# Closing graph layers: features as TensorE's stationary operand, the matrix as the moving one, 512 targets at a time

**Profile.** How to read it: one execution, slowest core, us unless ns; L and a number is a source line. 1 busy time by engine, 2 the same in 40 slices (tenths; PEclk the granted TensorE clock), 3 DMA queues, 4 the chain that set the end, 5 groups by cost and what they waited for, 6 DMA issues and landing times. The chain is left out here.

```text
span 1789.5 us, 33673 instructions
## 1 busy us (share of the span) xinstructions
PE 1306.9 (73%) x9845; PEld 1062.5 (59%) x9852; DVE 1477.5 (83%) x3346; ACT 852.4 (48%) x1693; POOL 1011.4 (57%) x1116
## 2 busy tenths in 40 slices
PE   1354626777877877777777777777877776688987
PEld 1112205666666666666666666666666654278977
DVE  6567765799999999999999999999999988745545
ACT  3775643454455544555555555555445543213630
POOL 1164347777777777777777777777777730000000
PEclk8687865699899999999999999999999998989989
DMA  4265666656566656666666656666655633800000
GB/s 106 12 235 219 243 260 171 174 174 177 175 175 175 177 174 180 175 175 175 175 177 175 176 174 177 174 175 177 174 169 169 178 95 108 361 1 2 2 2 19
DMA packets 95068, 277.85 MB, mean 155 GB/s; under 512 B 33482, under 2 KB 37551, under 8 KB 90214
## 3 DMA queue, kind: packets, MB, share of 16 engines
q0 software_dynamic: 56128, 164.32, 33.9%
q1 hardware_dynamic: 34642, 110.32, 16.4%
q10 hardware_dynamic: 4128, 1.05, 0.4%
HBM read 191.45 MB, written 84.18 MB: 154 GB/s over the span
## 5 line engine op out<-in xcount | busy, mean ns | idle before, releaser
L863 POOL DMA_INDIRECT att_ring<-message_table,l_msg_col x856 | 915.3, 1069 | 278.2 <-issue 254.5
L896 PE MATMUL att_part<-att_val,att_oh 128*128 128x265 f32 x1712 | 489.5, 433 | 187.8 <-ACT att_oh L1008 156.8
L896 PEld LDWEIGHTS att_part<-att_val,att_oh 128*128 128x128 f32 x1712 | 339.6, 209 | 280.1 <-ACT att_oh L1008 203.2
L961 ACT CAST att_windows<-att_cnt 128x500 f32 x400 | 229.6, 574 | 570.2 <-PE att_cnt L916 556.4
L1083 DVE TENSOR_TENSOR att_val<-att_ring,att_ex 128x1056 f32<-128x1056 f32 x214 | 267.4, 1249 | 0.9
L886 PE MATMUL att_xd<-l_node,att_ohT 128*128 x1712 | 245.6, 289 | 30.7 <-issue 24.9
L886 PEld LDWEIGHTS att_xd<-l_node,att_ohT 128*128 128x128 f32 x1712 | 218.9, 200 | 37.9 <-issue 37.9
L916 PE MATMUL att_cnt<-att_cell_h,att_lane_h 128*128 128x100 bf16 x1600 | 217.6, 268 | 0.0
L1072 DVE TENSOR_TENSOR g_sums<-g_sums,att_part 128x265 f32 x428 | 181.1, 423 | 34.5 <-PE att_part L896 20.1
L916 PEld LDWEIGHTS att_cnt<-att_cell_h,att_lane_h 128*128 128x128 bf16 x1600 | 143.7, 116 | 31.6 <-issue 5.9
L1008 ACT CAST att_oh<-att_oh 128x512 f32<-128x512 bf16 x214 | 141.2, 661 | 8.1 <-PE att_part L896 8.1
(11 more groups left out here) (354 smaller groups left out, 1802.1 us busy)
## 6 DMA issues: line engine op xcount, KB each, us to landing
matrix<-att_windows SPq DMA_DIRECT2D x80, 525.0 KB
message_table<-tab_row SPq DMA_DIRECT2D x25, 1476.0 KB, 7.2
tail_matrix<-matrix SPq DMA_DIRECT2D x8, 1950.0 KB, 17.0
att_ring<-message_table,l_msg_col POOLq DMA_INDIRECT x856, 3.2
tail_matrix<-matrix SPq DMA_DIRECT2D x2, 1975.0 KB, 27.2
att_brk<-breaks SPq DMA_DIRECT2D x27, 64.5 KB
rows<-prep_f SPq DMA_DIRECT2D x2, 816.0 KB
prep_w<-in_L_gnn_rel_weight ACTq DMA_DIRECT2D x2, 512.0 KB, 6.9
```

Of the source, the lines that this page charges most:

```text
L863: pool.indirect_dma_start(out=ring[:, t % RING, j, :], out_offset=None, in_=g.msg_dram[:, :], in_offset=bass.IndirectOffsetOnAxis(ap=g.msg ...
L896: m = pe.matmul(part[j][:, 0:OUTC], oh32[:, p % 2, 2 * j + h, :], val[:, p % 2, 2 * j + h, :], start=(h == 0), stop=(h == 1))
L961: act.copy(windows[:, bass.ds(at, BANKW)], cnt[r % 2][:, 0:BANKW]).then_inc(evacuated, 1)
```

**Old kernel.**

- Median of 3 runs: 1795.3 us (1794.57 to 1804.35)
- The profiled execution: 1791.35 us, span 1789.5 us
- Mean granted TensorE clock: 0.901
- Busy, share of span: PE 73%, PEld 59%, DVE 83%, ACT 48%, POOL 57%
- Setup, 0 to about 262 us: message table stored as 25 transfers of 1,476 KB
- Attention, about 262 to 1506 us: 
- Closing stage, about 1506 to 1789 us: matrix loads until about 1563 us, first layer's products from 1571 us

**Reference program.**

```python
def reference(x, src, dst, edge_type_8, rel_weight, attn_vec, rel_emb, W1, b1, W2, b2):
    x = layernorm(x + hyperbolic_attention(x, rel_weight, attn_vec, src, dst, edge_type_8))
    # layer 1: symmetric degree norm, times W1
    h = x * norm_out[:, None] @ W1
    x = layernorm(x + segment_sum(h[src], dst) * norm_in[:, None] + b1)
    # layer 2: the other direction (sums at src), times W2
    w = deg_inv_sqrt[src] * deg_inv_sqrt[dst]
    x = layernorm(x + relu(segment_sum(x[dst] * w[:, None], src) @ W2 + b2))
    # layer 3: means
    x = layernorm(x + segment_sum((x / out_deg[:, None])[src], dst) / in_deg[:, None])
    return x
```

**Modification.** In the three closing layers the features become the weights (128 columns, two parts of 64) and the matrix streams, up to 512 targets in one matmul. Sums then come out transposed, `[part and feature, target]`, so VectorE's merge and TensorE's turn of the sums fall away: ScalarE copies them, and a matmul with W stacked twice (for the last layer with two stacked identities) adds the parts and turns them back. The first two chunks of the outer layers are taken together, source chunk by source chunk, as features come. In the middle layer the blocks are turned in another order, so that a chunk's four stand side by side. The clearing of `x` and of the matrix's padding leaves VectorE; `x` is stored by tiles in the setup and comes back in one transfer, instead of row by row between the matrix's parts.

In the setup, the constants' block is gone and its work moved into `prepare`; six of fifteen comparisons move from ScalarE to VectorE; two weight inputs are transposed on the host; the ring has six rows, ScalarE takes three of four copies instead of three of five, and its roots for a batch come behind the next batch's first square. The clearing of `g.sums` moves from GpSimd in the setup to VectorE in the attention.

```diff
@@ prepare
-            pool.memset(g.sums_flat[:], 0.0).then_inc(sums_cleared, 1)
...
-                act.dma_start(w32[k * D:(k + 1) * D].rearrange("i (r h o) -> i r h o", r=R, h=H),
-                              rel_weight.rearrange("r h i o -> i r h o")).then_inc(w_loaded, 16)
+                act.dma_start(w32[k * D:(k + 1) * D], rel_weight.rearrange("i r h o -> i (r h o)")).then_inc(w_loaded, 16)
...
-            for c in range(CC):
+            for c in range(BY_SIGN):   # BY_SIGN = 9, CC = 15
                 a(act.activation(junk[:], start1[0:CI, :], ACT.Sign, bias=beside[:, c:c + 1], scale=-1.0, accum_out=signs[:, c:c + 1]))
...
+            for c in range(BY_SIGN, CC):
+                v(dve.tensor_scalar(junk2[:], start1[0:CI, :], number1[:, c:c + 1], 0.0, ALU.is_le, ALU.add, accum_out=signs[:, c:c + 1]))
...
+            sp.dma_start(g.x_dram[:, :], g.x[:].rearrange("p t d -> p (t d)")).then_inc(stored, 16)
@@ tables
-    ROWS = 4
+    ROWS = 6
-    COPIES = (1, 3)
+    COPIES = (1,)
-    by_vector = lambda hf: hf % 5 in COPIES
+    by_vector = lambda hf: hf % 4 in COPIES
...
+            def roots(k):
+                n, q = last_of(k) - k * BATCH + 1, k % 2
+                act.wait_ge(m2_ready, k + 1)
+                act.activation(u_nrm[:, q, 1, 0:n], m2[:, q, 0:n], ACT.Sqrt).then_inc(root, 1)
+                act.wait_ge(root, k + 1)
+                act.activation(th[:, q, 0:n], u_nrm[:, q, 1, 0:n], ACT.Tanh, scale=0.1).then_inc(tanh_done, 1)
...
                 act.activation(sq[:, hf % 2], pm[hf % 3][:], ACT.Square).then_inc(squared, 1)
+                if hf % 2 == 0 and k >= 1 and i == k * BATCH:
+                    roots(k - 1)
@@ attention
+                if t == 2:
+                    dve.memset(g.sums_flat[:], 0.0).then_inc(cleared, 1)
@@ graph_layers
-        blocks = [(i, j) for i in range(NT) for j in range(NT)]
+        blocks = [(i, j) for c in range(QUADS) for j in range(NT) for i in range(4 * c, min(4 * c + 4, NT))]
...
-                    sp.wait_ge(cleared, 1)
-                    sp.dma_start(x[:, 0:FULL, :], g.x_in[0:FULL * P, :].rearrange("(t p) d -> p t d", p=P)).then_inc(x_loaded, 16)
-                    sp.dma_start(x[0:REST, FULL, :], g.x_in[FULL * P:N, :]).then_inc(x_loaded, 16)
+                    sp.dma_start(x[:].rearrange("p t d -> p (t d)"), g.x_dram[:, :]).then_inc(x_loaded, 16)
...
+            def bank_free(q):
+                if q.no >= 3:
+                    pe.wait_ge(rT_ready, q.no - 2)
+
-                for i in range(NT):
-                    mm = pe.matmul(acc[q.no % 2][:, k].rearrange("p b d -> p (b d)"), matrix[:, j * P:(j + 1) * P, i],
-                                   parts[q.layer % 2][:, i].rearrange("p b d -> p (b d)"), start=(i == 0), stop=(i == NT - 1))
+            def products(q, sources):
+                n = q.count * P
+                for i in sources:
+                    mm = pe.matmul(acc[q.no % 3][:].rearrange("p k n -> p (k n)")[:, 0:n], parts[q.layer % 2][:, i].rearrange("p b d -> p (b d)"),
+                                   matrix[:, q.first * P:q.first * P + n, i], start=(i == 0), stop=(i == NT - 1))
+                if sources[-1] == NT - 1:
                     mm.then_inc(acc_ready, 1)
+
+            def first_products(layer, between=()):
+                pair = [Chunk(layer, c) for c in range(2)]
+                for c in range(QUADS):
+                    pe.wait_ge(parts_ready, layer * QUADS + c + 1)
+                    for q in pair:
+                        if c == 0:
+                            bank_free(q)
+                        products(q, range(4 * c, min(4 * c + 4, NT)))
+                    if c == 0:
+                        for q, w in between:
+                            times(q, w)
...
+                        w = q.count * P
+                        mm = pe.matmul(acc[q.no % 3][:].rearrange("p k n -> p (k n)")[:, 0:w], parts[1][:, j].rearrange("p b d -> p (b d)"),
+                                       flip[:, n % 4, k:k + q.count, :].rearrange("p k n -> p (k n)"), start=(j == 0), stop=(j == NT - 1))
...
+            first_products(2, [(Chunk(1, QUADS - 1), w2)])
+            for c in range(2, QUADS):
                 q = Chunk(2, c)
-                for k in range(q.count):
-                    products(q, k)
+                bank_free(q)
+                products(q, range(0, 8))
+                if c == 2:
+                    times(Chunk(2, 0), both)
+                products(q, range(8, 16))
+                times(Chunk(2, c - 1), both)
+                products(q, range(16, NT))
+            times(q, both)
...
-            def copy_turned(q):
-                act.wait_ge(turned, q.no + 1)
-                act.copy(rT[:, 0:q.count, :], tr[0:D, 0:q.count, :]).then_inc(rT_ready, 1)
+            def copy_sums(q):
+                act.wait_ge(acc_ready, q.no + 1)
+                if q.no >= 1:
+                    act.wait_ge(multiplied, q.no)
+                act.copy(rT[:, 0:q.count, :], acc[q.no % 3][:, 0:q.count, :]).then_inc(rT_ready, 1)
...
-            dve.memset(x[:], 0.0)
-            dve.memset(matrix[:, WINS * WIN:], 0.0).then_inc(cleared, 1)
-            dve.wait_ge(cleared, 1)
```

More of the change, by code:

```diff
@@ L166, in layer_norm_scalar @@
     eng.activation(st[:, 1, :], st[:, 1, :], ACT.Sqrt).then_inc(root_ready, 1)
[L169 to L190, removed]
@@ L193, in stage_edges @@
[L193 to L217, removed]
@@ L261, in _ @@
         def _(sp):
-            sp.wait_ge(cleared, 4)
-            for to, arr in ((e_dst, dst), (e_src, src), (e_et, et)):
+            for k, (to, arr) in enumerate(((e_dst, dst), (e_src, src), (e_et, et))):
+                if k == 0:
+                    sp.wait_ge(e_cleared, 1)
+                else:
+                    sp.wait_ge(cleared, 3)
                 sp.dma_start(to[0:FULL_LR], arr[0:FULL_LR * (EP // LR)].rearrange("(p n) -> p n", p=FULL_LR)).then_inc(edges_loaded, 16)
@@ L630, in _ @@
                     act.activation((kp, kn)[d][:], (kp, kn)[d][:], ACT.Copy, scale=BIG).then_inc(scaled, 1)
+            roots(BATCHES - 1)
         @block.vector
@@ L730, in _ @@
                     dve.sem_inc(m2_ready, 1)
-                if hf % 4 == 0 and k >= 1:
+                if hf % 4 == 1 and k >= 1:
                     invert(k - 1)
-                if hf % 4 == 1 and k >= 1:
+                if hf % 4 == 2 and k >= 1:
                     invert_coefficients(k - 1)
@@ L790, in attention @@
         landed = [s.sem(f"landed{k}") for k in range(RING)]
-        (primed, static_loaded, oh_ready, turned_ready, ohT_ready, oh32_ready, xd_ready, qd_ready, products,
+        (primed, cleared, static_loaded, oh_ready, turned_ready, ohT_ready, oh32_ready, xd_ready, qd_ready, products,
          val_ready, part_ready, part_taken, hot_ready, counted, evacuated, flushed, block_loaded, block_done) = (
-            s.sem(n) for n in ("primed", "static_loaded", "oh_ready", "turned_ready", "ohT_ready", "oh32_ready", "xd_ready",
+            s.sem(n) for n in ("primed", "cleared", "static_loaded", "oh_ready", "turned_ready", "ohT_ready", "oh32_ready", "xd_ready",
                                "qd_ready", "products", "val_ready", "part_ready", "part_taken", "hot_ready",
@@ L1241, in due @@
 def due(n, delay):
+    if n - delay in (-6, -5):
+        return Chunk(0, QUADS + 4 + n - delay)
     for c in range(QUADS - 1):
@@ L1269, in graph_layers @@
         flip = s.sb("flip", [P, 4, TURNS, P], F16)
-        rT = s.sb("rT", [D, 4, P])
+        rT = s.sb("rT", [P, 4, P])
         work = s.sb("work", [P, 4, 4, D])
-        r, y, sq, up = (work[:, k] for k in range(4))
+        y, sq, up = (work[:, k] for k in range(1, 4))
         mean, var = s.sb("mean", [P, 4]), s.sb("var", [P, 4])
-        w1, w2 = s.sb("w1", [D, D]), s.sb("w2", [D, D])
+        w1, w2, both = s.sb("w1", [P, D]), s.sb("w2", [P, D]), s.sb("both", [P, D])
         bias1, bias2 = s.sb("bias1", [P, D]), s.sb("bias2", [P, D])
@@ L1291, in graph_layers @@
         h_new = heads[:, :, 0, 0:D]
-        acc = [s.ps(f"acc{k}", [P, 4, 2, D]) for k in range(2)]
-        tr, pw = s.ps("tr", [P, 4, P]), s.ps("pw", [P, 8, D])
+        acc = [s.ps(f"acc{k}", [P, 4, P]) for k in range(3)]
+        pw = s.ps("pw", [P, 8, D])
         pt = [s.ps(f"pt{k}", [P, TURNS, P], F16) for k in range(4)]
@@ L1337, in _, with times @@
             sp.wait_ge(stored, 16 * QUADS)
+        @block.gpsimd
+        def _(pool):
+            pool.memset(matrix[:, WINS * WIN:], 0.0).then_inc(cleared, 1)
+            pool.tensor_tensor(both[:], g.ident[:, 0:D], g.ident[:, D:P], ALU.add).then_inc(both_ready, 1)
         @block.tensor
         def _(pe):
-            def turn_sums(q):
-                pe.wait_ge(merged, q.no + 1)
-                if q.no >= 1:
-                    pe.wait_ge(rT_ready, q.no)
-                for k in range(q.count):
-                    mm = pe.transpose(tr[0:D, k, :], r[:, k, :], g.ident[:])
-                mm.then_inc(turned, 1)
```

(234 more changed lines are left out.)

113 lines of the change are left out of this document (61 added, 52 removed).

**Outcome.** The kernel now needs 8.4% more time.

The changed kernel took 1945.2 us (1941.9 to 1948.0) against 1794.9 us before: a ratio of 1.084, with an interval of 1.080 to 1.087. It is slower by 150 us, where 64 us less was forecast.

What follows compares the result with a forecast made beforehand. The prediction took TensorE to set the pace in the closing layers. From 1795 us it took 45 (closing stage), 13 (setup) and 10 (tables), added 4 (clearing of the sums): 1731 us, 8 times in 10 within 1700 to 1768.

Steps and rivals of the forecast that it cites:

- the price of the new products: Outer layers: 512 strided columns run like the degree count, about 0.225 us, 5.6 us for a chunk's 25 against 7.3 us.
- The rival: Outer layers: 25-element stride halves the moving operand's rate, 0.43 us a matmul, about 1800 us; 0.04 within 0.5%, 0.04 slower.
- The argument that put the rival down: Outer layers: strided blocks took 73 ns for 128 columns, half rate would need over 100 ns; but those were weights.
- First layer: First outer layer of the closing stage: from 65.8 us to about 42 us, 24 us saved.
- Middle layer: Closing stage: keeps its 625 turns and as many columns, loses only the turn of the sums and waits, 5 us saved.
- last layer: Last outer layer: same products but no W before, 10 us saved, the filled gap ahead of it included.
- Head of the closing stage: Ahead of the layers: matrix parts no longer stand behind x's transfer, VectorE sheds two clearings, 6 us saved.
- Setup: Before the attention: 13 us saved by sooner edges, fewer ScalarE comparisons and no constants' block, and 10 us in the tables.
- The clearing of the sums: In the attention: it lands on busy VectorE and costs 4 us.
- the message tables: In the setup: ScalarE's 22.9 us of waits for the norms partly hidden by later roots and longer ring, 10 us saved.
- everything ahead of them: Setup before the tables: edges land sooner, six comparisons leave ScalarE's chain, the constants' block goes, 13 us saved.

**Why the prediction was wrong.**

**The main cause.** The prediction took the price of the new products from a row of another read. It said that 512 columns of the matrix, each 25 elements from the next, would run like those of the degree count (the matmuls that sum the matrix's columns as it lands, 500 neighbouring columns in 0.22 us), so in about 0.225 us. They take 0.883 us: with an f16 element every 25 elements (50 bytes) of a row, each element costs 1.72 ns, against 0.42 ns a column when they lie side by side (0.216 us / 512). The outer layers' products rose from 91.7 to 278.8 us and the kernel from 1795 to 1945 us. With the products reading the same number of elements side by side, and nothing else altered, they took 72.7 us and the kernel 1736.2 us. That difference of 209 us is the distance alone.

**The rival was named and undersized.** The prediction's strongest case against itself was just this: that the distance halves the rate, 0.43 us a product and 1800 us in all. The rate falls to a quarter. In a run with other distances, a product took 0.226, 0.340, 0.452 and 0.676 us at 2, 3, 4 and 6 elements, and 0.86 to 0.92 us from 8 to 32: the price follows the number of 16-byte pieces that are touched, and is level once each element lies in a piece of its own. The Trainium skill states the unit: "Advanced Engine Details and Errata", section "Memory Cachelines", has lines of 16 bytes in SBUF (the memory on the chip that operands are read from) and says that at least two hits on a line are needed to hide the latency. The break at 16 bytes agrees. The two hits don't: at a distance of 4, two elements to a line, a product took 0.452 us, twice the price of side by side, and only at four to a line (0.226 us) was it nearly gone. The measurement decides.

**The argument that put the rival down was the faulty step.** The prediction held against it that strided blocks passed at 73 ns for 128 columns, and that a slow fetch would need over 100 ns. It noted that those were weights, and still left only 0.08 for any outcome but a faster kernel. A full load of 128 weights and the streamed operand don't read alike. With the matrix as weights again and everything else of the change kept, a strided block took 67 ns and the kernel 1753.9 us. But with 120 instead of 128 columns in a block, the same distance cost 246 ns, and 120 columns side by side 56 ns. So a full load of 128 is read by a faster way; 128 fetches of 1.72 ns one after the other would be 220 ns. That it is fetched in several streams at once is the reading that fits, and no run shows the streams themselves. The Trainium skill has such a mechanism in "TensorE: Matmul & The Clock Gate", section "Weight-path perf modes — Fast Weight Load (FWL) and DoubleRow": a load of exactly 128 weights that aren't f32 goes as four chunks of 32 columns, strided or not. The runs agree as far as they go: 32 fetches of 1.72 ns are 55 ns, which fits into the 67 ns, and 120 fetches are 206 ns, of the 246 ns measured. So the 73 ns of before were not evidence on the streamed operand at all.

**The clock is a consequence.** It was 0.50 through nearly all of both outer layers, which invites the wrong reading. But at the start of the last layer products paced at 0.88 us with the clock still at 1.00, and kept that pace when it had fallen to 0.50. In the first layer it had fallen in the wait of 4.09 us ahead of the products and stayed at 0.50 to the layer's end; with the elements side by side it fell at the same place, but was back at 1.00 within the first two chunks and stayed there. The low clock costs only what runs at TensorE's own rate: eight matmul records of a chunk's f32 product with W took 1.78 us there, 1.00 us in the run with the elements side by side, and in that run a product took 0.427 us before the clock rose and 0.216 us after.

**The other terms.** In the run whose products read the elements side by side, they can be read against their forecast. First layer: 24 us saved forecast, 24.9 measured (65.8 to 40.9 us). Middle layer: 5 and 10.1; last layer: 10 and 6.7. (The gap ahead of the last layer, which the forecast counted with it, lies in the middle layer's stage here; the two together are 15 and 16.8.) Head of the closing stage: 6 and 2.4. Setup: 23 and 16.4. The clearing of the sums: 4 lost forecast; it took 5.6 us on VectorE, and the attention grew by 6.7 us in this run and by 3.0 us in the changed kernel, but traces of the same code differ there by more than the 4 us, so this term stays open. Together the stages of this trace save 53.8 us where the prediction had 64.

In the setup the two parts came out with their weights swapped. In the changed kernel the message tables went from 187.0 to 173.2 us (10 forecast, 13.8 measured; ScalarE's waits for the norms fell from 22.9 to 8.9 us), and everything ahead of them gave 1.5 us where 13 was forecast. Edges did land 5 us earlier, but VectorE lost that lead on three operations, 5.5 us longer in all than before, that ran while GpSimd multiplied and copied. Then the six comparisons (6.4 us) and a subtraction for the weights (2.2 us) stood on VectorE ahead of the splitting of x, so that TensorE's turns there began at 50.0 us instead of 40.9 us.

So without the distance the kernel takes 1736 us, near the 1731 us forecast, but in part by luck: only the first layer came out as forecast, and the other misses (5.1 us more saved in the middle layer, 3.3 to 6.6 us less in the last layer, the head and the setup) cancel in part. One assumption about one operand turned those 1736 us into 1945 us.

**What to carry to other kernels.**

A matmul's two operands need not read memory at the same price: before a strided tensor moves from the weights to the streamed side, measure or find a row of just that read, for a rate seen on the other side says nothing. Lay the streamed operand side by side, or so that at least four neighbours in the stream share 16 bytes (a distance of 2 in f16 cost 5% more than side by side, a distance of 4 twice as much), and keep strided f16 weights at the full 128 columns (120 cost 3.7 times as much here). When a low clock stands over slow matmuls, look for some that ran at the full clock.

**What the runs showed of the hardware that was not expected.**

From a distance of 2 on, the price of a strided stream in f16 rises in a straight line, 0.113 us per element of distance for 512 columns, and stops rising at 16 bytes, where it is 0.90 us. It doesn't depend on the granted clock (0.676 us at distance 6 and 0.88 us at distance 25, at 1.00 and at 0.50), while 512 columns side by side do (0.216 and 0.427 us).

A strided weight load of 120 columns is 3.7 times as dear as one of 128 (246 against 67 ns), and its price too is the same at both clocks.

A VectorE comparison of 102 x 96 elements, 0.25 us before, took 3.34 us in the changed kernel's setup, while a GpSimd multiplication of 7.90 us ran that the change had put there. The next two VectorE operations took 1.50 and 2.25 us (0.68 and 0.69 us before) while GpSimd multiplied and then copied. The other way round, a VectorE operation on 108 x 15 elements took 3.02 us before, beside a GpSimd clearing of 5.62 us, and 0.17 us in the changed kernel, where that clearing is gone. No run isolated this. The comparison in the kernel before, and then the overlap in the changed kernel:

```profile
27.57 0.25 DVE L363 TENSOR_TENSOR prep_below<-prep_lastf,prep_edge 102x96 bf16<-102x96 f32 x1
```

```profile
18.87 7.90 POOL L247 TENSOR_SCALAR l_node<-l0t_x 128x1600 f32<-128x1600 f32 x1 [13.15 <-DMA l0t_x<-in_x]
...
22.56 3.34 DVE L329 TENSOR_TENSOR prep_below<-prep_lastf,prep_edge 102x96 bf16<-102x96 f32 x1
```
